# Expert rows of a mixture layer in 16 blocks of 256 and 7 blocks of 128 rows

## The chip, the core and the metric

One Trainium2 chip, one of its cores. A program of the core runs on five engines, each with an instruction stream of its own: TensorE (PE, matrix products; its weight loads are shown apart as PEld), VectorE (DVE), ScalarE (ACT), GpSimd (POOL) and SyncE (SP, which here only issues DMAs). They meet through semaphores. The metric is the device time of one execution in microseconds, from a median over runs; the profile shows one further execution.

## The reference, cut to what matters

One transformer layer on 2 x 1024 tokens of width 512: layer norm, an attention whose keys are chosen by an index branch (128 for each query), and beside it a mixture of 8 experts of which each token uses 2. The change concerns the mixture:

```python
E, TOP_K, D, M = 8, 2, 512, 1792
router_probs = jax.nn.softmax(x_flat @ gate_w, axis=-1)
topk_w, topk_idx = jax.lax.top_k(router_probs, TOP_K)
topk_w = topk_w / jnp.sum(topk_w, axis=-1, keepdims=True)
idx_flat = topk_idx.reshape(-1)
sort_idx = jnp.argsort(idx_flat)
x_rep_sort = jnp.take(x_flat, sort_idx // TOP_K, axis=0)
group_sizes = jnp.bincount(idx_flat, length=E).astype(jnp.int32)
h = jax.lax.ragged_dot(x_rep_sort, w1, group_sizes)
h = jax.nn.silu(h) * jax.lax.ragged_dot(x_rep_sort, w3, group_sizes)
out_sort = jax.lax.ragged_dot(h, w2, group_sizes)
# back to token order, times topk_w, summed over the two; then x + attention + mixture
```

How many of the 4096 rows (2048 tokens, two experts each) go to which expert is known only when the kernel runs.

## The kernel before

**Stages.** For each of the two batches: projections, then the index branch with its choice of keys; then, batch by batch, attention heads two at a time and the output projection; then the experts; then a sum. All engines meet at a barrier (L435) between stages.

**Products in three.** Each fp32 product is three matmuls: both operands are split into a high part and a rest (`_hi`, `_lo`), and `three` (L438 to L442) issues hi x hi, hi x lo, lo x hi into one PSUM bank. So each tile that enters a product is first copied to `_hi` by ScalarE and subtracted to `_lo` by VectorE or GpSimd.

**Routing** (`route_start`, `route_ranks`, `route_end`, L909 to L969) runs on VectorE around the second batch's index branch. Its links each wait for the one before (`link`). It finds each token's two experts, counts rows by expert, and gives each expert as many blocks of 256 rows as its count needs. The static number of blocks is what any split of 4096 rows over 8 experts can need: `NBLK = (4096 - 8) // 256 + 8 = 23`. `owner` says which expert a block belongs to, `slots` which row of `xs_d` a token's row goes to. `xs_d` is filled with zeros by SP in the first stage (L503) and gets the rows by indirect DMAs during the first batch's attention.

**The expert stage.** 23 blocks of `BLK` = 256 rows, each with `KM` = 14 chunks of 128 of the 1792 inner columns, in a loop over blocks (the last one behind the loop). For each chunk TensorE does

- `up` (L1745 on): 24 matmuls with the chunk's gate and up weights `wgu` as the stationary operand and the block's transposed rows `xeT` as the moving one, 256 columns; gate in columns 0 to 255 of a PSUM bank, up in the rest
- `down_rows`: for each of the block's two tiles of 128 rows three matmuls of 512 columns, stationary `hT`, moving `wdn`

in the order `up(m + 1)`, `down(m)`; behind `down` of chunk 8 (`NEXT_ROWS`) the next block's rows are transposed (`turn_rows`, L1738, two tiles of four 128 x 128 transposes), and the next block's `up(0)` stands before this block's `down(13)`. Between them, for each chunk:

- ScalarE: `sg` = silu (L840), `hT_hi` (L842), `wgu_hi` of chunk m + 2 (L848), `wdn_hi` of chunk m + 1 (L858); behind chunks 9 and 10 a tile `xeT_hi` of the next block (L834); at the block's end the eviction `ye` of two PSUM banks (L867) and its DMA to `ys_d` (L869)
- VectorE: `hf` = silu x up (L1306), `hT_lo` (L1308), `wgu_lo` of chunk m + 2 (L1015), behind chunks 9 and 10 `xeT_lo` (L1298)
- GpSimd: `wdn_lo` (L1504)
- SP: reads the block's owner (`value_load`), and for each chunk loads 768 KB of weights into one of 7 buffers `we` (L481) as soon as the `_lo` parts of the chunk seven before are made; in the eighth chunk also the next block's rows `xe` (L484)

`wgu`, `wdn`, `hT`, `hf`, `sg` have two buffers each. `xeT` has two halves, chosen by the block's parity through a register.

**The end.** GpSimd gathers each token's two rows from `ys_d`, VectorE weighs and adds them.

## Time and profile before

| what | value |
|---|---|
| median of the runs (2 runs, 3591.78 to 3592.47) | 3592.12 us |
| the profiled execution's own time | 3590.4 us |
| its span, first to last instruction | 3588.5 us |
| mean granted TensorE clock | 0.946 |
| busy share of the span: PE, PEld, DVE, ACT, POOL | 89%, 79%, 61%, 48%, 39% |
| the chain that ended last: PE, DVE, issue, ACT, POOL, DMA | 72%, 11%, 9%, 3%, 2%, 1% |
| last transposes of rows in the expert stage, first ones | 3454.28, 2136.66 us |
| last block's eviction `ye` begins | 3534.00 us |

How to read it: the page cuts the span into stages only by its 40 slices; a share of the whole span says little about one stage. The expert stage takes from 2136.66 to 3534, 39% of the span. A matmul's duration in the trace is longer than the time until the next one starts, since they are pipelined; how fast TensorE goes is seen from start to start. The chain that ended last says at each moment what the kernel waited for.

### The profile page before, as it was taken

The page shows a single profiled execution, that of the slowest core. Times are in us where ns is not written, and L with a number is a line of the kernel's source. Part 1 is how long each engine was busy: PE and PEld are TensorE (multiplying, and loading weights), DVE is VectorE, ACT ScalarE, POOL GpSimd, SP SyncE. Part 2 cuts the span into 40 slices and gives each one's busy share as a digit, 9 for nine tenths or more (in the row PEclk, how much of TensorE's full clock was granted, in tenths as well). Part 3 has the DMA queues.
Part 4 walks back from the last instruction along what each step waited for, and adds up shares of the span by engine and source line. Part 5 has one row for each costly group of instructions (what it writes and reads, how often), then busy time and mean ns, then how long its engine had stood idle before and what let it go on. Part 6 is the DMA issues. An engine that isn't in the chain of part 4 may idle for free.

```text
span 3588.5 us, 60779 instructions
## 1 busy us (share of the span) xinstructions
PE 3203.1 (89%) x19240; PEld 2839.4 (79%) x19240; DVE 2195.9 (61%) x4120; ACT 1718.0 (48%) x3254; POOL 1390.6 (39%) x1130
## 2 busy tenths in 40 slices
PE   5796367769999998999999889999999999999993
PEld 5585346658888877788888779999999999999993
DVE  4698988878888883465555324545454545454544
ACT  3453223335555552355555425555555555555552
POOL 3452233323434342333333324344434444444445
PEclk8898678879999999999999999999999999999997
DMA  6201020021111115200000255555556565555556
GB/s 222 89 18 44 9 87 13 12 95 45 51 39 59 42 53 198 77 24 33 24 28 24 78 211 197 199 198 197 204 191 206 193 207 192 204 195 207 191 200 226
DMA packets 122081, 429.22 MB, mean 120 GB/s; under 512 B 13088, under 2 KB 20256, under 8 KB 119840
## 3 DMA queue, kind: packets, MB, share of 16 engines
q1 hardware_dynamic: 102000, 374.43, 30.2%
q0 software_dynamic: 6848, 29.36, 2.2%
q10 hardware_dynamic: 13168, 24.65, 1.9%
q8 instruction: 30, 0.49, 0.1%
q14 instruction: 35, 0.29, 0.0%
HBM read 353.95 MB, written 74.45 MB: 119 GB/s over the span
## 4 chain that ended last, share of the span: by engine, by line
PE 72%; DVE 11%; issue 9%; ACT 3%; POOL 2%; DMA 1%; DVEq 1%; SPq 0%; POOLq 0%; ACTq 0%
PE banks L440 24%; PE banks L441 23%; PE banks L442 23%; DVE m L986 2%; PE banks L1670 2%; DVE acc L994 2%; DVE PT_lo L1224 1%; DVE probs L1207 1%; ACT banks L697 1%; DVE acc L1125 1%; PE banks L1738 1%; POOL ow_lo L1488 1%; POOL g_a L1512 0%; DMA we<-in_we 0%; POOL g_b L1512 0%
## 5 line engine op out<-in xcount | busy, mean ns | idle before, releaser
L1504 POOL TENSOR_TENSOR wdn_lo<-we,wdn_hi 128x512 fp32r<-128x512 f32 x322 | 571.6, 1775 | 837.8 <-ACT wdn_hi L858 837.8
L440 PE MATMUL banks<-xeT_hi,wgu_hi 128*128 (+1 forms) x2576 | 730.1, 283 | 1.5 <-DVE xeT_lo L1298 1.5
L442 PE MATMUL banks<-xeT_hi,wgu_lo 128*128 (+1 forms) x2576 | 729.7, 283 | 0.0
L441 PE MATMUL banks<-xeT_lo,wgu_hi 128*128 (+1 forms) x2576 | 729.6, 283 | 0.0
L1442 POOL TENSOR_SCALAR probs<-probs,rinv 128x128 f32<-128x128 f32 (+6 forms) x224 | 349.5, 1568 | 688.7 <-DVE rinv L1213 688.7
L440 PEld LDWEIGHTS banks<-xeT_hi,wgu_hi 128*128 128x128 f32 x2576 | 494.1, 192 | 14.9 <-issue 1.9
L1015 DVE TENSOR_TENSOR wgu_lo<-we,wgu_hi 128x1024 fp32r<-128x1024 f32 x324 | 397.2, 1226 | 175.9 <-ACT wgu_hi L848 167.9
L441 PEld LDWEIGHTS banks<-xeT_lo,wgu_hi 128*128 128x128 f32 x2576 | 494.2, 192 | 11.6
L442 PEld LDWEIGHTS banks<-xeT_hi,wgu_lo 128*128 128x128 f32 x2576 | 494.1, 192 | 0.0
L1306 DVE TENSOR_TENSOR hf<-banks,sg 128x256 f32<-128x256 f32 x322 | 136.8, 425 | 373.8 <-ACT sg L840 373.8
L848 ACT ACTIVATE wgu_hi<-we 128x1024 fp32r<-128x1024 f32 x322 | 335.5, 1042 | 0.0
L840 ACT ACTIVATE sg<-banks 128x256 f32<-128x256 f32 x322 | 123.3, 383 | 440.7 <-PE banks L442 440.6
L1207 DVE CUSTOM_DVE_ANT_0 probs<-banks,acc 128x128 f32<-128x128 f32 (+7 forms) x256 | 192.2, 751 | 174.6 <-PE banks L442 174.1
L766 ACT ACTIVATE PT_hi<-banks 128x512 fp32r<-128x512 f32 (+3 forms) x384 | 187.7, 489 | 204.9 <-PE banks L1670 204.1
L440 PE MATMUL banks<-wdn_hi,hT_hi 128*128 128x512 f32 x644 | 254.8, 396 | 0.5 <-DVE hT_lo L1308 0.5
L441 PE MATMUL banks<-wdn_lo,hT_hi 128*128 128x512 f32 x644 | 254.5, 395 | 0.0
L442 PE MATMUL banks<-wdn_hi,hT_lo 128*128 128x512 f32 x644 | 250.6, 389 | 0.0
L1224 DVE TENSOR_TENSOR PT_lo<-banks,PT_hi 128x512 fp32r<-128x512 f32 (+3 forms) x384 | 208.4, 550 | 67.8 <-ACT PT_hi L766 67.2
L1308 DVE TENSOR_TENSOR hT_lo<-hf,hT_hi 128x256 fp32r<-128x256 f32 x322 | 137.4, 427 | 155.8 <-ACT hT_hi L842 155.8
L724 ACT ACTIVATE probs<-probs,nmax 128x128 f32<-128x128 f32 (+7 forms) x256 | 198.2, 774 | 66.6 <-DVE nmax L1207 66.4
L1125 DVE SCALAR_TENSOR_TENSOR acc<-banks,iw,acc 128x256 f32<-128x256 f32 (+6 forms) x224 | 190.4, 881 | 51.8 <-ACT banks L697 49.7
L697 ACT ACTIVATE banks<-banks 128x256 f32<-128x256 f32 (+6 forms) x224 | 154.0, 689 | 122.8 <-PE banks L442 120.5
(250 smaller groups left out, 7784.7 us busy)
## 6 DMA issues: line engine op xcount, KB each, us to landing
we<-in_we SPq DMA_DIRECT2D x324, 768.0 KB, 4.2
oT_d<-oT SPq DMA_DIRECT2D x64, 256.0 KB, 2.1
oT_raw<-oT_d SPq DMA_DIRECT2D x32, 512.0 KB, 3.4
xs_d<-zero SPq DMA_DIRECT2D x23, 512.0 KB, 5.5
xe<-xs_d SPq DMA_DIRECT2D x23, 512.0 KB, 5.6
ys_d<-ye ACTq DMA_DIRECT2D x23, 512.0 KB, 4.8
wh_raw<-in_wh SPq DMA_DIRECT2D x32, 320.0 KB, 2.9
ow_raw<-in_ow SPq DMA_DIRECT2D x32, 256.0 KB, 3.5
```

What stands on the lines that cost most here:

```text
L440: pe.matmul(out, left[0], right[0], start=start, stop=False, skip_group_check=True)
L441: pe.matmul(out, left[0], right[1], start=False, stop=False, skip_group_check=True)
L442: return pe.matmul(out, left[1], right[0], start=False, stop=stop, skip_group_check=True)
L697: act.activation(scores_psum(r, EXT[i]), scores_psum(r, EXT[i]), ACT.Relu).then_inc(relu_ok.sem, relu_ok.step)
L724: act.activation(a, a, ACT.Exp, bias=nmax[:, i:i + 1], scale=-1.0, accum_out=row_sum[:, i:i + 1]).then_inc(exps.sem, exps.step)
L848: act.activation(wgu[0][:, m % 2, :], we[:, r, 0:2 * D], ACT.Copy).then_inc(wguhi_ok.sem, wguhi_ok.step)
L1015: dve.tensor_tensor(wgu[1][:, q, :], we[:, r, 0:2 * D], plain(wgu[0][:, q, :]), ALU.subtract).then_inc(wgulo_ok.sem, wgulo_ok.step)
L1125: dve.scalar_tensor_tensor(a, scores_psum(r, EXT[i]), iw[:, i, bass.ds(h, 1)], a, ALU.mult, ALU.add).then_inc(acc_ok.sem, acc_ok.step)
L1207: dve.tensor_tensor_reduce(probs[:, OFF[i]:OFF[i + 1]], scores_psum(i % 2, EXT[i]), acc[:, OFF[i]:OFF[i + 1]], -SCALE, 3.0e38, ALU.add, AL ...
L1224: dve.tensor_tensor(PT[1][:, jj % 3, lo:512], banks[:, shared_bank(u, o), lo:512], plain(PT[0][:, jj % 3, lo:512]), ALU.subtract).then_inc ...
L1442: pool.tensor_scalar(a, a, rinv[:, i:i + 1], None, ALU.mult).then_inc(p_norm.sem, p_norm.step)
L1504: pool.tensor_tensor(wdn[1][:, 1 - q, :], we[:, (m + 1) % NWR, 2 * D:], plain(wdn[0][:, 1 - q, :]), ALU.subtract).then_inc(wdnlo_ok.sem, w ...
```

## The change

The rows are counted in units of 128: `UNITS = (4096 - 8) // 128 + 8 = 39` are what any split can need. They are made up of 16 blocks of 256 (`NPAIR`) and 7 of 128 (`NSINGLE`): 23 blocks again. `xs_d` and `ys_d` have 39 x 128 rows instead of 46 x 128, pairs first, then singles. The blocks run in groups of pair, pair, single (`GROUP`), seven times, with two pairs behind (`TAIL`); the loop's body is a group now, on each engine, and was one block. GpSimd's loop, which works on `wdn` alone, stays.

In a single block every step with a row dimension is half as wide: `sg`, `hf`, `hT_hi`, `hT_lo`, the moving operand of `up`, one tile instead of two in `down_rows`, `turn_rows`, `xeT` and `ye`. Steps on weights keep their size, and so does the weights' DMA. In `turn_rows` the wait for the tile's own predecessor becomes one wait for all tiles before the block.

Routing gives each expert as many pairs as leave at most 128 of its rows over, and a single for those; where the 16 pairs or the 7 singles run out, rows go to the other kind. That takes more links in `route_end`.

The first lines are constants, `block_number` and the two beside it are new; of the engines' parts the core stands here.

```diff
 BLK = 256
-NBLK = (2 * T - NE) // BLK + NE
-ROWS = NBLK * BLK
+UNITS = (2 * T - NE) // P + NE
+NPAIR = T // P
+NSINGLE = UNITS - 2 * NPAIR
+NBLK = NPAIR + NSINGLE
+ROWS = UNITS * P
+UNITS_MAX = T // P
...
+GROUP = (2, 2, 1)
+GROUP_TILES = sum(GROUP)
+GROUPS = NSINGLE
+TAIL = NPAIR - 2 * NSINGLE
+def block_number(it, j):
+    return it * len(GROUP) + j
+def first_tile(it, j):
+    return it * GROUP_TILES + sum(GROUP[:j])
...
-        xs_blk = xs_d.rearrange("(k a p) d -> k p a d", p=P, a=2)
-        ys_blk = ys_d.rearrange("(k a p) d -> k p a d", p=P, a=2)
+        xs_pair = xs_d[0:NPAIR * BLK].rearrange("(k a p) d -> k p a d", p=P, a=2)
+        ys_pair = ys_d[0:NPAIR * BLK].rearrange("(k a p) d -> k p a d", p=P, a=2)
+        xs_one = xs_d[NPAIR * BLK:].rearrange("(k p) d -> k p d", p=P)
+        ys_one = ys_d[NPAIR * BLK:].rearrange("(k p) d -> k p d", p=P)
...
+            def block_owner(it, j):
+
+                n = it * 2 + j if j < 2 else it + NPAIR
+                cell = owner[0:1, n:n + 1] if isinstance(n, int) else owner[0:1, bass.ds(n, 1)]
+                return sp.value_load(cell, min_val=0, max_val=NE - 1)
+
+            def block_rows(it, j):
+
+                if GROUP[j] == 2:
+                    sp.dma_start(xe[:], xs_pair[it * 2 + j]).then_inc(xe_in.sem, xe_in.step)
+                else:
+                    sp.dma_start(xe[:, 0, :], xs_one[it]).then_inc(xe_in.sem, xe_in.step)
+
+            def block_loads(it, j, expert, chunks, last):
...
-                    with sp.Fori(0, NBLK) as k:
-                        sp.dma_start(xs_blk[k], zero[:]).then_inc(zero_out.sem, zero_out.step)
+                    with sp.Fori(0, NPAIR) as k:
+                        sp.dma_start(xs_pair[k], zero[:]).then_inc(zero_out.sem, zero_out.step)
+                    with sp.Fori(0, NSINGLE) as k:
+                        sp.dma_start(xs_one[k], zero[:, 0, :]).then_inc(zero_out.sem, zero_out.step)
...
-            with sp.Fori(1, NBLK - 1) as k:
-                expert = sp.value_load(owner[0:1, bass.ds(k, 1)], min_val=0, max_val=NE - 1)
-                block_loads(k, expert, range(KM), False)
-            expert = sp.value_load(owner[0:1, NBLK - 1:NBLK], min_val=0, max_val=NE - 1)
-            block_loads(NBLK - 1, expert, range(KM), True)
+            block_loads(0, 0, expert, range(NWR, KM), False)
+            for j in range(1, len(GROUP)):
+                block_loads(0, j, block_owner(0, j), range(KM), False)
+            with sp.Fori(1, GROUPS) as it:
+                for j in range(len(GROUP)):
+                    block_loads(it, j, block_owner(it, j), range(KM), False)
+            for j in range(TAIL):
+                block_loads(GROUPS, j, block_owner(GROUPS, j), range(KM), j == TAIL - 1)
...
-            def inner(k, m):
-                c, q = k * KM + m, m % 2
+            def inner(it, j, m):
+                c, q, n = block_number(it, j) * KM + m, m % 2, GROUP[j] * P
                 act.wait_ge(gu_full.sem, gu_full.at(c))
-                act.activation(sg[:, q, :], banks[:, 2 + q, 0:BLK], ACT.Silu).then_inc(silu_ok.sem, silu_ok.step)
+                act.activation(sg[:, q, 0:n], banks[:, 2 + q, 0:n], ACT.Silu).then_inc(silu_ok.sem, silu_ok.step)
                 act.wait_ge(h_ok.sem, h_ok.at(c))
-                act.activation(hT[0][:, q, :], hf[:, q, :], ACT.Copy).then_inc(hhi_ok.sem, hhi_ok.step)
-
+                act.activation(hT[0][:, q, 0:n], hf[:, q, 0:n], ACT.Copy).then_inc(hhi_ok.sem, hhi_ok.step)
...
-                act.activation(ye[:], banks[:, 6:8, :], ACT.Copy).then_inc(ye_ok.sem, ye_ok.step)
-                act.wait_ge(ye_ok.sem, ye_ok.at(k))
-                act.dma_start(ys_blk[k], ye[:]).then_inc(ye_out.sem, ye_out.step)
+                if GROUP[j] == 2:
+                    act.activation(ye[:], banks[:, 6:8, :], ACT.Copy).then_inc(ye_ok.sem, ye_ok.step)
+                    act.wait_ge(ye_ok.sem, ye_ok.at(k))
+                    act.dma_start(ys_pair[it * 2 + j], ye[:]).then_inc(ye_out.sem, ye_out.step)
+                else:
+                    act.activation(ye[:, 0, :], banks[:, 6, :], ACT.Copy).then_inc(ye_ok.sem, ye_ok.step)
+                    act.wait_ge(ye_ok.sem, ye_ok.at(k))
+                    act.dma_start(ys_one[it], ye[:, 0, :]).then_inc(ye_out.sem, ye_out.step)
...
-                link(dve.tensor_tensor(r_cnt[:], over(src[:, NTT - 1, :].unsqueeze(2), [P, NE, NE]), over(lim8[:].unsqueeze(1), [P, NE, NE]), ALU.is_gt))
-                link(dve.tensor_reduce(r_n[:, 0, :], r_cnt[:], AX.X, ALU.add))
-                link(dve.tensor_copy(r_n[:, 1, :], r_n[:, 0, :]))
+                shape = [P, NE, UNITS_MAX]
+                link(dve.tensor_tensor(r_cnt[:], over(src[:, NTT - 1, :].unsqueeze(2), shape), over(limits[:].unsqueeze(1), shape), ALU.is_gt))
+                by_two = r_cnt[:].rearrange("p e (h two) -> p e h two", two=2)
+                link(dve.tensor_reduce(r_n[:, 0, 0, :], by_two[:, :, :, 1], AX.X, ALU.add))
+                link(dve.tensor_reduce(r_n[:, 0, 1, :], r_cnt[:], AX.X, ALU.add))
+                link(dve.tensor_copy(r_n[:, 1], r_n[:, 0]))
                 at, to, w = 1, 2, 1
                 while w < NE:
-                    link(dve.tensor_copy(r_n[:, to, 0:w], r_n[:, at, 0:w]))
-                    link(dve.tensor_tensor(r_n[:, to, w:], r_n[:, at, w:], r_n[:, at, 0:NE - w], ALU.add))
+                    link(dve.tensor_copy(r_n[:, to, :, 0:w], r_n[:, at, :, 0:w]))
+                    link(dve.tensor_tensor(r_n[:, to, :, w:], r_n[:, at, :, w:], r_n[:, at, :, 0:NE - w], ALU.add))
                     at, to, w = to, at, 2 * w
-                link(dve.tensor_tensor(r_ow[:], over(iotab[:].unsqueeze(2), [P, NBLK, NE]), over(r_n[:, at, :].unsqueeze(1), [P, NBLK, NE]), ALU.is_ge))
+                link(dve.tensor_tensor(r_x[:], r_n[:, at], r_n[:, 0], ALU.subtract))
+                link(dve.tensor_scalar(r_x[:, 0, :], r_x[:, 0, :], float(NPAIR), None, ALU.min))
+                link(dve.tensor_scalar(r_end[:, 0, :], r_n[:, at, 0, :], float(NPAIR), None, ALU.min))
+                link(dve.scalar_tensor_tensor(r_end[:, 1, :], r_end[:, 0, :], -2.0, r_n[:, at, 1, :], ALU.mult, ALU.add))
+                link(dve.scalar_tensor_tensor(r_x[:, 1, :], r_x[:, 0, :], -2.0, r_x[:, 1, :], ALU.mult, ALU.add))
+                for lo, n, ends in ((0, NPAIR, 0), (NPAIR, NSINGLE, 1)):
+                    link(dve.tensor_tensor(r_ow[:, lo:lo + n], over(iotab[:, 0:n].unsqueeze(2), [P, n, NE]),
+                                           over(r_end[:, ends, :].unsqueeze(1), [P, n, NE]), ALU.is_ge))
                 link(dve.tensor_reduce(r_of[:], r_ow[:], AX.X, ALU.add))
                 link(dve.tensor_scalar(r_of[:], r_of[:], float(NE - 1), None, ALU.min))
                 link(dve.tensor_copy(owner[:], r_of[0:1, :]))
-                link(dve.tensor_tensor(r_n[:, to, :], r_n[:, at, :], r_n[:, 0, :], ALU.subtract))
-                link(dve.tensor_scalar(r_n[:, to, :], r_n[:, to, :], float(BLK), None, ALU.mult))
-                link(dve.tensor_tensor(dst[:], r_rank[:], over(r_n[:, to, :].unsqueeze(1), full), ALU.add))
+                link(dve.tensor_tensor(r_lim[:], r_end[:, 0, :], r_x[:, 0, :], ALU.subtract))
+                link(dve.scalar_tensor_tensor(r_far[:], r_lim[:], -2.0, r_x[:, 1, :], ALU.mult, ALU.add))
+                link(dve.scalar_tensor_tensor(r_far[:], r_x[:, 0, :], -2.0, r_far[:], ALU.mult, ALU.add))
+                link(dve.tensor_scalar(r_far[:], r_far[:], 2.0 * NPAIR, float(P), ALU.add, ALU.mult))
+                link(dve.tensor_scalar(r_end[:, 1, :], r_x[:, 1, :], float(NSINGLE), float(-P * (NSINGLE + 2)), ALU.is_ge, ALU.mult))
+                link(dve.tensor_tensor(r_far[:], r_far[:], r_end[:, 1, :], ALU.add))
+                link(dve.tensor_scalar(r_lim[:], r_lim[:], float(BLK), None, ALU.mult))
+                link(dve.tensor_scalar(r_x[:, 0, :], r_x[:, 0, :], float(BLK), None, ALU.mult))
+                link(dve.tensor_copy(dst[:], r_rank[:]))
                 link(dve.tensor_tensor(dst[:, 1:, :], dst[:, 1:, :], src[:, 0:NTT - 1, :], ALU.add))
+                link(dve.tensor_tensor(r_ge[:], dst[:], over(r_lim[:].unsqueeze(1), full), ALU.is_ge))
+                link(dve.tensor_tensor(r_ge[:], r_ge[:], over(r_far[:].unsqueeze(1), full), ALU.mult))
+                link(dve.tensor_tensor(dst[:], dst[:], r_ge[:], ALU.add))
+                link(dve.tensor_tensor(dst[:], dst[:], over(r_x[:, 0, :].unsqueeze(1), full), ALU.add))
...
-            def turn_rows(k):
-                pe.wait_ge(xe_in.sem, xe_in.at(k))
-                for a in range(2):
-                    pe.wait_ge(xelo_ok.sem, xelo_ok.at(k * 2 + a, 2))
+            def turn_rows(it, j):
+                pe.wait_ge(xe_in.sem, xe_in.at(block_number(it, j)))
+                pe.wait_ge(xelo_ok.sem, xelo_ok.at(first_tile(it, j), 1))
+                for a in range(GROUP[j]):
...
-                        last = three(pe, banks[:, 2 + q, w * BLK:w * BLK + BLK], cut(wgu, slice(None), q, slice(w * D + c * P, w * D + c * P + P)),
-                                     cut(xeT, slice(None), at(half + c)), c == 0, c == KD - 1)
+                        last = three(pe, banks[:, 2 + q, w * BLK:w * BLK + n], cut(wgu, slice(None), q, slice(w * D + c * P, w * D + c * P + P)),
+                                     cut(xeT, slice(None), at(half + c), slice(0, n)), c == 0, c == KD - 1)
...
-                for a in range(2):
+                for a in range(GROUP[j]):
                     last = three(pe, banks[:, 6 + a, :], cut(hT, slice(None), q, slice(a * P, a * P + P)), cut(wdn, slice(None), q), m == 0, m == KM - 1)
...
-            with pe.Fori(0, NBLK - 1) as k:
-                products(k, False)
-            products(NBLK - 1, True)
+            with pe.Fori(0, GROUPS) as it:
+                for j in range(len(GROUP)):
+                    products(it, j, False)
+            for j in range(TAIL):
+                products(GROUPS, j, j == TAIL - 1)
```

## Rows read from the trace of the kernel before

**Rows 1.** Stretches: window, us, engines busy (count), clock, DMA share, GB/s
```profile
1600.00:1700.00 100.00, 99.34 (x584) 85.90 (x583) 59.37 (x139) 54.95 (x114) 36.36 (x25) 1.00 0.08 27
2200.00:2700.00 500.00, 500.00 (x3537) 469.77 (x3536) 250.61 (x364) 279.38 (x489) 204.19 (x117) 1.00 0.58 200
```

**Rows 2.** Chain of waits in order of time, expert stage: start us, us, what
```profile
2183.36 0.87 PE banks L1738 x8
...
3454.28 0.87 PE banks L1738 x8
```

**Rows 3.** Timeline of TensorE, a wide chunk: start us, us, line, operation
```profile
2700.93 0.40 PE L440 MATMUL banks<-wdn_hi,hT_hi 128*128 128x512 f32 x1
...
2702.31 0.28 PE L440 MATMUL banks<-xeT_hi,wgu_hi 128*128 x1
...
2705.18 0.40 PE L440 MATMUL banks<-wdn_hi,hT_hi 128*128 128x512 f32 x1
...
2706.57 0.28 PE L440 MATMUL banks<-xeT_hi,wgu_hi 128*128 x1
```

**Rows 4.** Timeline of TensorE in attention, matmuls of 128 columns
```profile
1237.98 0.22 PE L440 MATMUL banks<-kT_hi,qn_hi 128*128 128x128 f32 x1
1238.05 0.27 PE L441 MATMUL banks<-kT_lo,qn_hi 128*128 128x128 f32 x1
...
1238.60 0.28 PE L440 MATMUL banks<-wh_hi,ckvT_hi 128*128 128x128 f32 x1
...
1241.28 0.33 PE L440 MATMUL banks<-kT_hi,qn_hi 128*128 128x256 f32 x1
```

**Rows 5.** Timeline of ScalarE, VectorE and GpSimd in that chunk
```profile
2701.12 0.38 ACT L840 ACTIVATE sg<-banks 128x256 f32<-128x256 f32 x1 [1.49 <-PE banks L442]
...
2703.27 0.61 ACT L858 ACTIVATE wdn_hi<-we 128x512 fp32r<-128x512 f32 x1
...
2703.40 1.23 DVE L1015 TENSOR_TENSOR wgu_lo<-we,wgu_hi 128x1024 fp32r<-128x1024 f32 x1 [0.52 <-ACT wgu_hi L848]
...
2703.96 1.81 POOL L1504 TENSOR_TENSOR wdn_lo<-we,wdn_hi 128x512 fp32r<-128x512 f32 x1 [2.45 <-ACT wdn_hi L858]
```

**Rows 6.** Groups by line and form: count | busy us, mean ns | idle
```profile
L766 ACT ACTIVATE PT_hi<-banks 128x128 fp32r<-128x128 f32 x64 | 17.1, 267 | 21.3 <-PE banks L1670 21.3
...
L1224 DVE TENSOR_TENSOR PT_lo<-banks,PT_hi 128x128 fp32r<-128x128 f32 x64 | 18.3, 286 | 20.0 <-ACT PT_hi L766 20.0
```

**Rows 7.** Timeline of ScalarE at a block's end
```profile
2206.33 1.01 ACT L867 ACTIVATE ye<-banks 128x1024 f32<-128x1024 f32 x1
...
2208.89 0.37 ACT L840 ACTIVATE sg<-banks 128x256 f32<-128x256 f32 x1
```

**Rows 8.** DMA issues: line, count, KB each, median us from issue to landing
```profile
we<-in_we SPq DMA_DIRECT2D x324, 768.0 KB, 4.2
```

**Rows 9.** Chain of waits in order of time, end of the second index branch
```profile
758.76 0.17 DVE r_n L954
758.92 0.02 issue
...
762.18 0.30 DVE r_mk L967
```

**Rows 10.** Timeline of SyncE's queue, end of the first stage
```profile
81.99 0.84 SPq L508 DMA_DIRECT2D wi_raw<-in_wi  x2
113.59 0.33 SPq L510 DMA_DIRECT2D idx_c<-in_idx_c  x1
```

**Rows 11.** DMA queues, 2136 to 3534: packets, MB, share of 16 engines
```profile
q8 instruction: 7, 0.11, 0.0%
```

**Rows 12.** Timeline of TensorE, expert stage's start; in brackets idle time before
```profile
2136.66 1.97 PE L1738 MATMUL banks<-ident,xe 128*128 128x128 f32 x8 [14.07 <-ACTq L435]
...
2140.48 0.41 PE L441 MATMUL banks<-xeT_lo,wgu_hi 128*128 128x256 f32 x1
2140.69 0.41 PE L442 MATMUL banks<-xeT_hi,wgu_lo 128*128 128x256 f32 x1
```

More of the change, by code:

```diff
@@ L162, in build @@
         iota8 = place("iota8", [P, NE])
-        lim8 = place("lim8", [P, NE])
-        iotab = place("iotab", [P, NBLK])
+        limits = place("limits", [P, UNITS_MAX])
+        iotab = place("iotab", [P, NPAIR])
         BATCH = cursor[0]
@@ L573, in _ @@
                 if b == B - 1:
-                    expert = sp.value_load(owner[0:1, 0:1], min_val=0, max_val=NE - 1)
-                    sp.dma_start(xe[:], xs_blk[0]).then_inc(xe_in.sem, xe_in.step)
-                    block_loads(0, expert, range(NWR), False)
+                    expert = block_owner(0, 0)
+                    block_rows(0, 0)
+                    block_loads(0, 0, expert, range(NWR), False)
                 if b < B - 1:
@@ L1292, in _, with tile_lo @@
                 barrier(dve, 5 + 2 * b)
-            def rows_lo(k, halves=(0, 1)):
-                for a in halves:
-                    dve.wait_ge(xehi_ok.sem, xehi_ok.at(k * 2 + a))
-                    dve.tensor_tensor(xeT[1][:, parity(k), a * P:a * P + P], banks[:, a, :].rearrange("p (k t) -> p k t", k=KD),
-                                                  plain(xeT[0][:, parity(k), a * P:a * P + P]), ALU.subtract).then_inc(xelo_ok.sem, xelo_ok.step)
-            def chunks(k, last):
+            def tile_lo(it, j, a):
+                half = parity(block_number(it, j))
+                dve.wait_ge(xehi_ok.sem, xehi_ok.at(first_tile(it, j) + a))
+                dve.tensor_tensor(xeT[1][:, half, a * P:a * P + P], banks[:, a, :].rearrange("p (k t) -> p k t", k=KD),
+                                              plain(xeT[0][:, half, a * P:a * P + P]), ALU.subtract).then_inc(xelo_ok.sem, xelo_ok.step)
@@ L1302, in chunks @@
+            def chunks(it, j, last):
+                n, after = GROUP[j] * P, following(it, j)
                 for m in range(KM):
-                    c, q = k * KM + m, m % 2
+                    c, q = block_number(it, j) * KM + m, m % 2
                     dve.wait_ge(silu_ok.sem, silu_ok.at(c))
                     dve.wait_ge(hlo_ok.sem, hlo_ok.at(c, 2))
-                    dve.tensor_tensor(hf[:, q, :], banks[:, 2 + q, BLK:2 * BLK], sg[:, q, :], ALU.mult).then_inc(h_ok.sem, h_ok.step)
+                    dve.tensor_tensor(hf[:, q, 0:n], banks[:, 2 + q, BLK:BLK + n], sg[:, q, 0:n], ALU.mult).then_inc(h_ok.sem, h_ok.step)
@@ L1313, in _ @@
-            rows_lo(0)
-            with dve.Fori(0, NBLK - 1) as k:
-                chunks(k, False)
-            chunks(NBLK - 1, True)
+                    if not last and 0 < m - NEXT_ROWS <= GROUP[after[1]]:
+                        tile_lo(*after, m - NEXT_ROWS - 1)
+            for a in range(GROUP[0]):
+                tile_lo(0, 0, a)
+            with dve.Fori(0, GROUPS) as it:
+                for j in range(len(GROUP)):
+                    chunks(it, j, False)
+            for j in range(TAIL):
+                chunks(GROUPS, j, j == TAIL - 1)
@@ L1778, in _ @@
+            for j in range(TAIL):
+                products(GROUPS, j, j == TAIL - 1)
             barrier(pe, 8)
```

104 lines of the change are left out of this document (55 added, 49 removed).

## The prediction

> **What bounds the kernel now.** After the page I read the busy times by stretch of time: they show which engine sets which stage. In 1600 to 1700 (attention) and again in 2200 to 2700 (the expert blocks) TensorE is busy all the time, at a granted clock of 1.00, while VectorE, ScalarE and GpSimd are each at about half [rows 1]. All that the change touches lies in the expert stage, apart from the routing arithmetic and the clearing of `xs_d`.
>
> The chain of waits in order of time gives the period of that stage: the eight transposes of a block's rows come at 2183.36 and, 21 blocks later, at 3454.28 [rows 2]. (3454.28 - 2183.36) / 21 = 60.52 us for a block, with 0.87 us of transposes in it, so (60.52 - 0.87) / 14 = 4.26 us for each of its 14 chunks. The matmul timeline of one chunk agrees: six `down` matmuls of 512 columns start at 2700.93, the next 24 `up` matmuls of 256 columns at 2702.31, the next `down` at 2705.18 [rows 3]. So a `down` matmul takes 1.38 / 6 = 0.230 us and an `up` matmul 2.87 / 24 = 0.119 us, one behind the other with no hole between chunks or blocks. What shortens TensorE's list here shortens the kernel, until another engine comes last.
>
> **What the change does to TensorE's list.** Seven of 23 blocks (one in three, j = 2 of the group) shrink from 256 to 128 rows. That is 7 x 14 = 98 chunks and 7 row tiles.
>
> `down`: three matmuls instead of six (the loop over a has one turn), still 512 columns wide. 98 x 3 x 0.230 = 67.6 us less.
>
> `up`: still 24 matmuls, with 128 columns instead of 256. Half the columns isn't half the time. The value projections in attention have this form and the same order of left and right operands: 24 matmuls of 128 columns from 1238.60 to 1241.28 [rows 4], so 2.68 / 24 = 0.112 us each. Against 4.26 - 1.38 = 2.88 us that is 0.20 us less in a chunk, 98 x 0.20 = 19.6 us. I take this value: same shape, same engine state, sustained over 24 in a row. The bounds are 0.119 us (nothing gained: the expert operands are addressed through registers, which the row doesn't have) and 0.07 us (a run's first narrow matmul lets the next start after 1238.05 - 1237.98, the others don't [rows 4]).
>
> The Trainium skill (TensorE: Matmul & The Clock Gate, section Back-to-back issue gap) states about 81 ns for a sustained matmul of 128 columns with its weight load. The trace disagrees with 0.112 us; by the page `up` would take 1.94 us in a narrow chunk and the gain on it would be 92 us in place of 19.6.
>
> Transposes: 7 tiles x 4 x 0.87 / 8 us = 3.0 us less.
>
> Together a narrow chunk is 2.68 + 0.69 = 3.37 us, and the stage is 67.6 + 19.6 + 3.0 = 90.2 us shorter, if TensorE stays the one that comes last.
>
> **Whether the others can follow at 3.37 us.** The tight chain is the one for the next but one chunk's weights: `silu` of chunk m, `hf`, `hT_hi`, `wgu_hi` on ScalarE, `wgu_lo` on VectorE, then `up` of chunk m + 2. In a wide chunk it runs from 2701.12 to 2703.40 + 1.23 = 2704.63 [rows 5], 3.51 us, and `up` of m + 2 starts at 2706.57 [rows 3]: 5.45 us after the `silu`, where the matmuls between are 1.38 + 2.88 + 1.38 = 5.64, so it sees 0.19 less than they take. In a narrow block it has 0.69 + 2.68 + 0.69 - 0.19 = 3.87 us. Even without any saving, 3.51 fits, with 0.36 us left. Three of its steps get narrower: ScalarE's PSUM copy of 128 columns takes 0.27 us and VectorE's subtraction 0.29 [rows 6], against 0.38 to 0.43 for 256, some 0.12 us each. That leaves 0.72 us. ScalarE's work for a chunk, from `silu` to the end of `wdn_hi`, is 2703.27 + 0.61 - 2701.12 = 2.76 us, and GpSimd's `wdn_lo` 1.81 us [rows 5]: both under 3.37.
>
> At a block's end ScalarE also evicts `ye` and issues its DMA: 2.56 us from the start of `ye` to the next `silu` [rows 7]. On entering a narrow block the two `silu` lie 1.38 + 2.68 = 4.06 us apart, and ScalarE has 2.15 us (to the start of `wdn_hi`) - 0.36 + 2.56 = 4.35 us to do: 0.29 us late, inside the 0.72. I cost this at nothing; without narrower steps it would be 0.65 - 0.36 = 0.29 us at 7 places, 2 us.
>
> Weights: a chunk still loads 768 KB, now every 3.37 us. The load lands 4.2 us after its issue [rows 8] and seven buffers cover several chunks; DMA is busy 0.58 of the time at 200 GB/s [rows 1], so about 0.58 x 4.26 / 3.37 = 0.73 in a narrow block. No cost. `xe` and `ye` of narrow blocks are half as large and stay hidden.
>
> **What it adds.** The routing chain on VectorE gets longer: one more reduction, five links for the two kinds of ends, one more comparison for owners, eight links where two stood for the offsets, and six wide ones where two stood. That is 13 short and 4 wide links. They lie on the chain that ended last: a short one takes 0.17 + 0.02 us, a wide one 0.30 + 0.02 [rows 9]. 13 x 0.19 + 4 x 0.32 = 3.8, with the doubled comparison 4 us more. Bounds: 3 to 6.
>
> Clearing `xs_d` moves 15% fewer bytes; the queue that does it is done at 81.99 and then stands until 113.59 [rows 10], so this gives nothing.
>
> Code: TensorE's loop body grows from one block to three. In the whole expert stage one of the two instruction queues, by its bytes TensorE's, fetched 7 packets, 0.11 MB [rows 11]: by that size one pass over the body and one over the last block, and none for the rounds between. Whether a body nearly three times as long is still held, no row shows. There are six jumps back. Below: nothing. Above: at each a whole transfer on the path, 4.2 us [rows 8], 25 us. I take nothing: before the jump stand the next block's first 24 `up` matmuls, 2.88 us of work that the array still does meanwhile.
>
> **The sum.** The profiled execution took 3590.4 us, 1.7 below the median of 3592.1. 3590.4 - 90.2 + 4 = 3504.2; beside the median, 3506 us.
>
> **The rivals.**
> 1. The loop body is fetched anew and the fetch shows. For it: the growth from about 0.06 MB to nearly three times that, and the packets above. Against: the matmuls ahead of the jump, and straight code costs nothing (the first pass shows no hole in the period). It counts from where it leaves the forecast's own range, 9 us, 1.5 us at a jump, up to the 25 us: 3515 to 3531. Beside it, the Trainium skill (Runtime: NRT & Kernel Launch, section Instruction fetch mechanics) gives TensorE's instruction buffer 128 KiB, 2048 instructions, and says that a jump to what lies outside it waits for a fetch; the body would have over 2400, matmuls and weight loads alone. No run here shows a loop of that size yet.
> 2. `up` doesn't get shorter at all, since its operands are addressed through registers: 19.6 us fewer, 3525. Against: wide matmuls so addressed take the 0.119 us above [rows 3], with no hole between them.
> 3. The chain through ScalarE and VectorE comes last in narrow blocks. It spans two chunks, so x us beyond the 0.72 cost x / 2 a chunk: 20 us need a chain 1.1 us longer than worked out. 3510 to 3530.
> 4. The other side: TensorE's clock falls in narrow blocks, where the array does less per matmul. At the lower level an `up` matmul takes 2140.69 - 2140.48 = 0.21 us [rows 12], 1.8 times as long. A narrow chunk would take about 1.8 x 3.37 = 6.0 us, 2.7 more: 98 x 2.7 = 260 us on top, 3770. It decides from a third of the narrow chunks on, where the 0.89 us that each saves are used up; at 60% it is slower by 2%. Against: that level stands just behind the 14.07 us for which TensorE had been idle [rows 12], and at unbroken work the clock is 1.00 [rows 1].
> 5. Narrow matmuls run at the array's pace of 0.07 us. Then a chunk's matmuls are 1.68 + 0.69 and the chain of the weights sets (3.15 + 0.19 + 1.68) / 2 = 2.5 us: 98 x 1.75 = 171 us less, 3422. Beside it, the skill's 81 ns would give about 3433. Against: 24 narrow matmuls in a row at 0.112.
>
> **Chances.** Forecast 0.70 (its own range 3497 to 3514: the routing's bounds, 0.002 us either way on the narrow pitch), rival 1 0.11, rival 2 0.06, rival 3 0.05, rival 4 0.04, rival 5 0.04. 2%, about what a measurement of this kernel can tell from no change, is 3520. Faster by more: 0.70, 0.05 of rival 1, 0.02 of rival 3, 0.04 of rival 5, 0.81. Within: 0.06 + 0.06 + 0.03 = 0.15. Slower: 0.04. The range 3497 to 3528 leaves out rivals 4 and 5 and the ends of the others.
>
> **What would show it.** In the profile after: wide blocks with a chunk period of 4.26 us, narrow ones with 3.37; `up` in narrow blocks at 0.112 us; no wait of TensorE inside a block; a group of three blocks lasting about 60.1 + 60.5 + 48 us. Rival 1 shows as holes at one block border in three and more packets in the instruction queue; rival 3 as TensorE waiting for `wgu_lo`; rival 4 as a granted clock below 1.00 in every third block. The forecast is wrong if a narrow chunk takes over 3.5 us.

## The result: 3535.72 us, 1.6% faster, with the jump back of TensorE's loop in the open

The changed kernel takes 3535.72 us (3535.22 to 3536.23) against 3592.12: a ratio of 0.984, 95% interval 0.9824 to 0.9856. The forecast was 3506. Of 86 us 56 came. The profiled execution took 3536.23 us.

The page of the changed kernel: span, busy time by engine, and from its third part the queue that fetches instructions (packets, MB, share of 16 engines).

```profile
span 3534.4 us, 59696 instructions
...
PE 3123.1 (88%) x18918; PEld 2769.4 (78%) x18918; DVE 2171.5 (61%) x4130; ACT 1691.3 (48%) x3247; POOL 1390.5 (39%) x1130
...
q8 instruction: 112, 1.84, 0.2%
```

The other engines' shares are where they were. The instruction queue is not: from 2139 to 3480 it moved 89 packets, where before it moved 7 in the whole expert stage [rows 11].

First what came out as worked out. TensorE's timeline in a narrow block (start us, us, line, operation), the first `down` matmul of two chunks in a row:

```profile
2276.35 0.45 PE L472 MATMUL banks<-wdn_hi,hT_hi 128*128 128x512 f32 x1
...
2279.74 0.44 PE L472 MATMUL banks<-wdn_hi,hT_hi 128*128 128x512 f32 x1
```

3.39 us for a narrow chunk, 3.37 forecast; wide chunks are as before [rows 3]. But the stage itself, from its first transposes to the last block's eviction (timeline, then chain of waits):

```profile
2141.75 1.97 PE L1821 MATMUL banks<-ident,xe 128*128 128x128 f32 x8 [13.59 <-ACTq L467]
```

```profile
3478.47 1.03 ACT ye L917
```

is 3478.47 - 2141.75 = 1336.7 us, 60.6 less than the 1397.3 of before, and not 90.2. The waits of TensorE in this stage (who waited for whom: us in total, times, longest) say where 20 us of it are:

```profile
PE banks L472 <- DVE wgu_lo L1094: 19.9, 6, 3.8
```

Six waits, and six is the number of jumps back. The first of them in TensorE's timeline:

```profile
2318.50 0.39 PE L474 MATMUL banks<-wdn_hi,hT_lo 128*128 128x512 f32 x1
2322.63 0.38 PE L472 MATMUL banks<-xeT_hi,wgu_hi 128*128 x1 [3.74 <-DVE wgu_lo L1094]
2322.85 0.28 PE L473 MATMUL banks<-xeT_lo,wgu_hi 128*128 x1
...
2323.51 0.41 PE L472 MATMUL banks<-xeT_hi,wgu_hi 128*128 x1
2323.72 0.41 PE L473 MATMUL banks<-xeT_lo,wgu_hi 128*128 x1
```

Two things are to be seen. The last `down` matmul ahead of the jump starts at 2318.50, the first matmul behind it at 2322.63: 4.13 us where 0.23 is usual. The six take 4.13, 3.36, 4.15, 3.38, 3.99 and 3.26 us, 22.3 - 6 x 0.23 = 20.9 us too much. And from 2323.51 on an `up` matmul takes 0.21 us: the granted clock is 0.50, the lower level, 1.2 GHz, for 13 to 17 matmuls behind five of the six holes. That is 7.4 us more. Together 28.3 us of the 29.6 that the stage lacks against the forecast's 90.2. The clock just behind the first hole (window, us, engines, clock, DMA share, GB/s):

```profile
2324.00:2326.00 2.00, 2.00 (x11) 2.00 (x11) 0.00 (x0) 0.00 (x0) 0.00 (x0) 0.50 0.88 312
```

The releaser that the row names misleads. The `wgu_lo` which this `up` needs had ended at 2317.78, ahead of the hole; the one named, from 2320.50 on, belongs to the next chunk. What came late was TensorE's own code, as the following runs show.

### The profile page after: what moved, and what is told of

Its sections match the earlier page's. It is cut to its first block, busy times and chain, and to the rows that moved or that the text cites. A ratio compares the mean times of both kernels' runs of the same rounds, so it can differ in the third digit from the quotient of the medians.

```text
span 3534.4 us, 59696 instructions
## 1 busy us (share of the span) xinstructions
PE 3123.1 (88%) x18918; PEld 2769.4 (78%) x18918; DVE 2171.5 (61%) x4130; ACT 1691.3 (48%) x3247; POOL 1390.5 (39%) x1130
## 4 chain that ended last, share of the span: by engine, by line
PE 70%; DVE 12%; issue 9%; ACT 3%; DMA 2%; POOL 1%; DVEq 1%; SPq 0%; POOLq 0%; ACTq 0%
PE banks L472 23%; PE banks L473 22%; PE banks L474 22%; DVE m L1065 2%; PE banks L1753 2%; DVE acc L1073 2%; DVE PT_lo L1303 1%; DVE acc L1204 1%; DVE probs L1286 1%; ACT banks L746 1%; POOL ow_lo L1571 1%; PE banks L1821 1%; DMA g_b<-ys_d,slots 1%; DVE scaled L1190 0%; DMA we<-in_we 0%
## 5 line engine op out<-in xcount | busy, mean ns | idle before, releaser
L1386 DVE TENSOR_TENSOR hf<-banks,sg 128x256 f32<-128x256 f32 (+1 forms) x322 | 123.9, 385 | 339.8 <-ACT sg L888 339.8
L888 ACT ACTIVATE sg<-banks 128x256 f32<-128x256 f32 (+1 forms) x322 | 113.0, 351 | 423.8 <-PE banks L474 423.7
L472 PE MATMUL banks<-wdn_hi,hT_hi 128*128 128x512 f32 x546 | 221.3, 405 | 0.5 <-DVE hT_lo L1388 0.5
L473 PE MATMUL banks<-wdn_lo,hT_hi 128*128 128x512 f32 x546 | 215.9, 395 | 0.0
L1388 DVE TENSOR_TENSOR hT_lo<-hf,hT_hi 128x256 fp32r<-128x256 f32 (+1 forms) x322 | 126.2, 392 | 145.2 <-ACT hT_hi L890 145.2
L474 PE MATMUL banks<-wdn_hi,hT_lo 128*128 128x512 f32 x546 | 213.4, 391 | 0.0
```

Source lines behind the costliest of these rows:

```text
L472: pe.matmul(out, left[0], right[0], start=start, stop=False, skip_group_check=True)
L473: pe.matmul(out, left[0], right[1], start=False, stop=False, skip_group_check=True)
L474: return pe.matmul(out, left[1], right[0], start=False, stop=stop, skip_group_check=True)
```

## Is it the jump, and whose

**Theory A**: TensorE's loop body of three blocks no longer stays with the engine, and each jump back waits for a fetch. **Rival B**: the other engines' longer loops, or late weights. **Rival C**: the border between a narrow and a wide block.

In the program's own instruction list TensorE's body has 927 instructions before the change (a matmul and its weight load are two) and 2,662 after it.

### TensorE's seven rounds written out

```diff
-            with pe.Fori(0, GROUPS) as it:
+            for it in range(GROUPS):
                 for j in range(len(GROUP)):
                     products(it, j, False)
```

> The changed kernel, with TensorE's seven rounds over a group written out one behind the other: no jump back on TensorE; the other engines keep their loops, and every instruction does what it did. Theory A (TensorE's loop body of three blocks, some 2,700 instructions, is fetched anew at each of the six jumps back, and the array stands meanwhile): the six holes and the low clock behind them go, 20.9 + 7.4 us, so about 3507 us. Rival B (the holes belong to the other engines' longer loops, or to weights that come late at the group's border): they stay, about 3536. Rival C (they belong to the border between a narrow and a wide block): they stay too, 3536.

Measured: 3506.21 us (3505.69 to 3506.73), ratio 0.9761 (0.9741 to 0.9781). The border of narrow and wide at the same place:

```profile
2317.93 0.39 PE L474 MATMUL banks<-wdn_hi,hT_lo 128*128 128x512 f32 x1
2318.16 0.28 PE L472 MATMUL banks<-xeT_hi,wgu_hi 128*128 128x256 f32 x1
```

0.23 us, no hole; ScalarE, VectorE and SyncE kept their long loops. B and C fall. That is the forecast's sum to 0.2 us, and not by errors that cancel: the expert stage is 1307.8 us, 89.6 shorter than before, where 90.2 were forecast. So its other terms hold, and the miss, 29.5 us, is the jumps. From 2139 to 3455 the instruction queue still moves 77 packets, against 89: straight code is fetched too, but ahead of need.

### One block in every loop: wide blocks first, narrow ones behind

```diff
-GROUP = (2, 2, 1)
+GROUP = (2, 1)
...
 def block_number(it, j):
-    return it * len(GROUP) + j
+    return it + j * NPAIR
...
+            with pe.Fori(0, NPAIR - 1) as it:
+                products(it, 0, False)
+            products(NPAIR - 1, 0, False)
+            with pe.Fori(0, NSINGLE - 1) as it:
+                products(it, 1, False)
+            products(NSINGLE - 1, 1, True)
```

The other engines' loops are cut in the same way.

> The changed kernel, with the 16 wide blocks first and the 7 narrow ones behind, so that every engine's loop holds one block again, as before (15 rounds over a wide block, one wide block written out, 6 rounds over a narrow one, one written out). Theory A: no body over some 930 instructions of TensorE, so no holes at any of the 21 jumps: 3506 to 3508 us. Rival B, if other engines' loops are at fault: 3506 too, since all loops are short here. Rival C: one border between the kinds is left in place of 13, so about 3512 with a hole there. The forecast's own sum without its loop code gives 3506.

Measured: 3504.70 us (3503.59 to 3506.13), ratio 0.9756 (0.974 to 0.9773); from 2139 to 3450 the instruction queue moves 13 packets in place of 89. This beats both kernels; from the written-out one it can't be told apart.

### The kernel before, with two and three blocks in TensorE's body

```diff
-            with pe.Fori(0, NBLK - 1) as k:
-                products(k, False)
-            products(NBLK - 1, True)
+            with pe.Fori(0, 7) as it:
+                for j in range(3):
+                    products(it * 3 + j, False)
+            for k in range(21, NBLK):
+                products(k, k == NBLK - 1)
```

With two blocks it is the same edit with 11 rounds of two, and one block behind.

> The kernel before, with TensorE's loop over the blocks taken three blocks at a time (7 rounds, the last two blocks behind): same instructions in the same order, no narrow block, and the other engines loop over one block as before. Theory A: six jumps back to a body of about 2,750 instructions, each a hole of about 3.5 us and some 1.2 us of low clock: 3592 + 28 = 3620 us. Rivals B and C: no hole, 3592.

> The kernel before, with TensorE's loop taken two blocks at a time (11 rounds, the last block behind): a body of about 1,830 instructions and ten jumps back. Theory A says only that a body that fits costs nothing. If what fits is 2,048 instructions, as the Trainium skill has it (Runtime: NRT & Kernel Launch, section Instruction fetch mechanics): 3592 us and no instruction packets in the rounds. If less fits: ten holes of 4.7 us, 3639. Rivals B and C: 3592.

Measured: 3603.90 us with three (1.0033, 1.0022 to 1.0044), 3606.11 with two (1.0038, 1.0023 to 1.0054). Holes at every jump, six and ten, with no narrow block anywhere: A again. But both sizes were missed. A body of two blocks, 1,818 instructions, is fetched anew too. The Trainium skill (Runtime: NRT & Kernel Launch, section Instruction fetch mechanics) gives TensorE room for 2,048; for a loop the runs don't bear that out. And the holes, start to start, are 1.3 to 2.2 us here, with no fall of the clock: a jump costs 14.3 / 10 = 1.4 us with two blocks and 12.1 / 6 = 2.0 with three, against 29.5 / 6 = 4.9 in the changed kernel. The first jump with two blocks:

```profile
2266.74 0.39 PE L442 MATMUL banks<-wdn_hi,hT_lo 128*128 128x512 f32 x1
2268.27 0.38 PE L440 MATMUL banks<-xeT_hi,wgu_hi 128*128 128x256 f32 x1 [1.14 <-issue]
```

So length says, as far as these runs go, whether a jump costs, and something else how much.

## What sets the price of a jump

The instruction packet of each jump can be placed to 0.1 us in the view of the DMA queues. In the changed kernel, 2319.70 to 2319.80 (packets, MB, share of 16 engines):

```profile
q8 instruction: 1, 0.02, 60.1%
```

The first matmul behind it comes 2.8 us later, and this is much the same everywhere. What differs is where the packet stands against the last matmul ahead of the jump:

| kernel (first hole) | last matmul starts | packet | next matmul starts |
|---|---|---|---|
| changed | 2318.50 | 2319.7 | 2322.63 |
| before, two blocks in the body | 2266.74 | 2265.4 | 2268.27 |
| changed, an eighth of the weights | 2316.29 | 2315.1 | 2317.97 |
| changed, jump behind the `up` matmuls | 2487.06 | 2487.6 | 2490.31 |

The packets come around the end of a chunk's weight load: in the changed kernel the queue of the loads takes 77% of the DMA engines' time from 2318.5 to 2319.0, 33% in the next half microsecond, 0.6% in the one with the packet. In narrow blocks these loads follow each other more closely, and the one at the block's end is later against TensorE's list. The list's own waits don't hold the fetch up: the last one ahead of the first jump, for `hT_lo`, is over at 2315.89, 3.9 us before the packet.

Three theories. **D1**: what stands ahead of the jump covers the fetch, and three narrow `down` matmuls cover little. **D2**: the fetch waits behind the weight load in flight. **D3**: TensorE doesn't read ahead.

### The jump moved behind the 24 up matmuls

```diff
+            with pe.Fori(0, GROUPS - 1) as it:
+                down_rows(it, len(GROUP) - 1, KM - 1)
+                for j in range(len(GROUP) - 1):
+                    products(it + 1, j, False)
+                steps(it + 1, len(GROUP) - 1)
```

`steps` is `products` without the last `down`; the first group stands ahead of the loop.

> The changed kernel, with TensorE's jump back moved: it stands behind the next block's first 24 up matmuls and ahead of the last three down matmuls of the narrow block (first group written out, five jumps back). In the profiles so far the instruction packet of a jump comes just as a weight load of the chunk ends, and the next matmul starts about 3.0 us behind that packet; the last down matmuls started 1.0 us ahead of it in the changed kernel, 1.5 us behind it in the kernel before with two blocks in its body. D1 (cover: TensorE reads ahead through the list, and the hole is 3 us less what still stands ahead of the jump; three narrow-block down matmuls are 0.69 us, 24 wide up matmuls 2.86): holes of about 0.3 us, 3508. D2 (queue: the fetch stands behind the weight load in flight, so the packet comes at the load's end wherever the jump is): the hole is now ahead of the down matmuls and ends at the same time, so it is about 4 us, with the low clock behind it: 5 x 4.9, 3530. D3 (TensorE doesn't read ahead at all): 3.0 us and a little, 5 x 4.2, 3527.

Measured: 3530.72 us (3530.58 to 3530.86).

```profile
2487.06 0.28 PE L474 MATMUL banks<-xeT_hi,wgu_lo 128*128 x1
2490.31 0.49 PE L472 MATMUL banks<-wdn_hi,hT_hi 128*128 128x512 f32 x1 [2.97 <-issue]
```

The hole moved with the jump and is nearly as long, 3.25 to 3.59 us at five jumps, although 2.86 us of matmuls stand right ahead of it. D1 falls. By the time (24.5 us over the written-out kernel, 4.9 a jump) D2 is met, and D3 with 3527 is not far; by the hole's length D3, "3.0 us and a little", is nearer than D2's 4 us. Nor does the packet stand where D2 has it: it comes at 2487.6, and the queue of the loads still has all the engines at 2487.90 to 2488.00 (packets, MB, share of 16 engines):

```profile
q1 hardware_dynamic: 7, 0.04, 102.4%
```

So this run doesn't decide between D2 and D3.

### An eighth of the weights

```diff
-                    sp.dma_start(we[:, r, :], io["we"][expert * KM + m]).then_inc(we_in[r].sem, we_in[r].step)
+                    if isinstance(it, int) and it == 0 and j == 0:
+                        sp.dma_start(we[:, r, :], io["we"][expert * KM + m]).then_inc(we_in[r].sem, we_in[r].step)
+                    else:
+                        sp.dma_start(we[:, r, 0:192], io["we"][expert * KM + m][:, 0:192]).then_inc(we_in[r].sem, we_in[r].step)
```

> The changed kernel, but from the second block on each chunk loads an eighth of its weights (192 of 1,536 columns, 96 KB in place of 768); the rest of the buffer keeps what the first block left there, so the outputs are others. TensorE's list and its jump back are those of the changed kernel. D2 (the fetch stands behind the weight load): the packet comes as soon as TensorE reaches the jump, the holes shrink to 3.0 us less what it reads ahead, 1.5 to 2.2 us, and the clock doesn't fall behind them: 3506 + 6 x 1.9 = 3517. D1 and D3 (cover alone sets the hole): they stay at 3.3 to 4.1 us with the clock's fall, 3535. If the weights themselves were what is late at the jump, there would be no hole at all: 3507.

Measured: 3516.47 us (3515.93 to 3517.00).

```profile
2316.29 0.39 PE L474 MATMUL banks<-wdn_hi,hT_lo 128*128 128x512 f32 x1
2317.97 0.38 PE L472 MATMUL banks<-xeT_hi,wgu_hi 128*128 x1 [1.30 <-issue]
```

TensorE's list is unchanged, the holes shrink to 1.58 to 2.17 us, and the clock falls behind one of six. At the first jump the packet now stands 1.2 us ahead of the last matmul's start, where it stood 1.2 us behind it. So TensorE does read ahead past that matmul, against D3, and the weight traffic delays the fetch, by 2.0 us in the mean of the six jumps. That it does so as a queue on the same DMA engines is argued from the packets' place, and the packet within a load above doesn't fit its simplest form; no run shows the order within an engine.

### The same body, begun one block later, and moved in the list

```diff
+            products(0, 0, False)
+            with pe.Fori(0, GROUPS) as it:
+                products(it, 1, False)
+                products(it, 2, False)
+                products(it + 1, 0, False)
+            products(GROUPS, 1, True)
```

> The changed kernel, with TensorE's loop begun one block later: the first wide block written out, then seven rounds of wide, narrow, wide, the last block behind. Body as long as before, six jumps back too, but each stands behind a wide block's six down matmuls and ahead of a wide block. Both D1 and D2 expect holes as in the kernel before with a long body, 1.3 to 1.9 us, and no fall of the clock: 3506 + 6 x 1.6 = 3516. If the length of the body alone set the price (theory A as first put, 4.7 us a jump): 3535.

Measured: 3557.74 us (3554.98 to 3560.49), a plain miss of 42 us.

```profile
2379.09 0.39 PE L474 MATMUL banks<-wdn_hi,hT_lo 128*128 128x512 f32 x1
2381.48 0.38 PE L472 MATMUL banks<-xeT_hi,wgu_hi 128*128 x1 [2.00 <-issue]
2381.70 0.28 PE L473 MATMUL banks<-xeT_lo,wgu_hi 128*128 x1
2385.48 0.58 PE L474 MATMUL banks<-xeT_hi,wgu_lo 128*128 x1 [3.50 <-issue]
```

Each jump has two holes: the expected one of 1.5 to 2.4 us, then two matmuls, then one of 3.8 to 4.8 behind a second packet (at 2383.1), and the low clock for some 21 matmuls. The code comes in pieces, it seems, and the loop began at a piece's last instructions. The next run writes one round of an earlier loop out, which only moves this body 98 instructions on.

> As the kernel with TensorE's loop begun one block later (3557.7 us), with one round of an earlier loop (two heads' output rows of the second batch, 98 instructions) written out, so that the same loop body lies 98 instructions further in the list. With the loop begun one block later, every jump back had two holes: one of 1.5 to 2.4 us, then two matmuls, then another of 3.8 to 4.8 us behind a packet of its own. Theory E (fetches come in pieces, and there the loop's first instructions were the last of a piece, so the next piece had to be fetched with nothing to do meanwhile): moved by 98 instructions the second hole goes, one of 1.5 to 2.4 is left, 3506 + 6 x 1.7 = 3516. Rival (the second hole belongs to the order of the blocks, or to the next chunk's weights): two holes stay, 3557.

Measured: 3517.04 us (3516.74 to 3517.34), one hole of 1.5 to 2.2 us at each jump. The first one:

```profile
2377.20 0.39 PE L474 MATMUL banks<-wdn_hi,hT_lo 128*128 128x512 f32 x1
2378.74 0.38 PE L472 MATMUL banks<-xeT_hi,wgu_hi 128*128 x1 [1.16 <-issue]
2378.95 0.28 PE L473 MATMUL banks<-xeT_lo,wgu_hi 128*128 x1
2379.07 0.28 PE L474 MATMUL banks<-xeT_hi,wgu_lo 128*128 x1
```

Theory E is borne out: 40.7 us hung on where the loop begins in the list, and the stage needs 89 packets where it needed 95, one less at each of the six jumps. In the changed kernel's stage 89 packets move 1.46 MB, 16.4 KB each. The Trainium skill (Runtime: NRT & Kernel Launch, section Instruction fetch mechanics) has pieces of 16 KiB, 256 instructions; the trace agrees in size.

## How long a loop may be

With the wide blocks first, TensorE's narrow loop was taken two blocks at a time (`products(it * 2, 1, False)`, `products(it * 2 + 1, 1, False)`, three rounds): 1,632 instructions.

> The changed kernel with the wide blocks first and the narrow ones behind, TensorE taking the narrow ones two at a time: a body of about 1,670 instructions, two jumps back. A body of one wide block, about 912, was held; one of two, about 1,830, was fetched anew with some 9 packets a round. If what is held reaches 1,670: 3505 us and no packets in those rounds. If not: a hole of 3 to 4 us at two jumps, 3513, and some 8 packets a round.

Measured: 3506.40 us (3505.97 to 3506.83), no hole, and no instruction packet from 3201 to 3403, while the second and third round run: held. Then the same body, moved in the list so that it lies over 8 pieces and not 7:

> As the kernel with wide blocks first and narrow ones two at a time (3506 us, the narrow body of 1,632 instructions held), with the last three wide blocks and one round of an earlier loop written out, so that the same narrow body lies 1,868 instructions further in the list. Counted in pieces of 256 instructions (16 KiB: the Trainium skill, Runtime: NRT & Kernel Launch, section Instruction fetch mechanics), with the piece border that the loop begun one block later shows just behind its first instructions, the body lay over 7 pieces there and lies over 8 here; the body of two wide blocks that was fetched anew lay over 8. If a loop is held up to 7 pieces: two holes of 3 to 4 us, with packets in each round, 3512. If it is held by its length alone (more than 1,632, less than 1,818): no holes, 3505.

Measured: 3657.92 us (3656.40 to 3659.43), slower than before the change (1.0183, 1.0154 to 1.0213). Holes at both jumps, 3.93 and 3.75 us, packets in each round: held at one place and fetched anew at another, with the same length. The Trainium skill (Runtime: NRT & Kernel Launch, section Instruction fetch mechanics) gives TensorE 128 KiB, refilled in blocks of 16 KiB, which makes 8 pieces by our estimate; the runs fit that if one of the 8 is for the piece ahead, which is argued and not shown. But two holes are not 152 us, and this too was missed, by 146 us. The busy time by stretch (window, us, engines, clock, DMA share, GB/s) before the first hole, behind it, and later:

```profile
3190.00:3214.00 24.00, 24.00 (x195) 23.01 (x194) 13.37 (x22) 14.89 (x29) 12.56 (x8) 1.00 0.66 226
3240.00:3300.00 60.00, 60.00 (x256) 57.28 (x256) 17.32 (x29) 19.05 (x37) 17.57 (x10) 0.50 0.34 119
...
3370.00:3385.00 15.00, 15.00 (x122) 14.42 (x121) 7.26 (x13) 8.30 (x17) 6.72 (x5) 1.00 0.54 177
```

TensorE works without a break and yet at clock 0.50 from 3219.0 to 3369.2, 150 us, and as long behind the second jump. A narrow chunk takes 6.40 us there in place of 3.38. This is rival 4 of the forecast, with another trigger.

## One hole without any fetch

In the kernel with the wide blocks first, one wait more at one block's start (`held`), for the last wide block or for the second narrow one; for the latter TensorE's first two narrow blocks are also written out ahead of their loop:

```diff
-            def products(it, j, last):
+            def products(it, j, last, held=False):
+                if held:
+                    pe.wait_ge(wdnlo_ok.sem, wdnlo_ok.at(block_number(it, j) * KM + 1))
```

> The changed kernel with the wide blocks first and the narrow ones behind (3504.7 us), with one wait more: at the start of the last wide block TensorE waits for GpSimd's wdn_lo of that block's second chunk, which comes some 5 us after the last down matmul. One hole of about 5 us, no fetch in it, wide matmuls behind it. In the runs so far a hole of 3.3 to 4.8 us ahead of a wide block was followed by the lower clock for 14 to 22 up matmuls and no longer. F1 (how long the clock stays low goes by what follows the hole): 5 us and 2 us on top, 3512. F2 (it goes by the fetches of the body): no fall of the clock, 3510.

> The same wait at the start of the second narrow block: one hole of about 5 us, no fetch in it, narrow matmuls behind it. In the kernel with the narrow body that lies over 8 pieces the clock stayed at the lower level for 150 us behind each jump, 24 narrow chunks at 6.40 us in place of 3.38. F1 (a single hole ahead of narrow matmuls keeps the clock low that long, whatever made it): 3504.7 + 5 + 24 x 3.02 = 3582. F2 (the fetches did it): 3510.

Measured: 3514.22 us (3513.55 to 3514.89) ahead of wide matmuls, 3581.43 (3580.30 to 3583.45) ahead of narrow ones, as F1 had it. The holes are alike:

```profile
3059.38 0.39 PE L471 MATMUL banks<-wdn_hi,hT_lo 128*128 128x512 f32 x1
3064.31 0.58 PE L469 MATMUL banks<-xeT_hi,wgu_hi 128*128 128x256 f32 x1 [4.55 <-POOL wdn_lo L1585]
```

```profile
3166.71 0.40 PE L471 MATMUL banks<-wdn_hi,hT_lo 128*128 128x512 f32 x1
3171.80 0.48 PE L469 MATMUL banks<-xeT_hi,wgu_hi 128*128 128x128 f32 x1 [4.69 <-POOL wdn_lo L1585]
```

Behind the wide one the clock is back at 3069, after 21 `up` matmuls, and behind the narrow one long after (windows again, first of the wide one, then of the narrow one):

```profile
3064.00:3069.00 5.00, 4.69 (x22) 4.69 (x23) 0.00 (x0) 0.00 (x0) 0.26 (x1) 0.51 0.56 200
3070.00:3090.00 20.00, 20.00 (x144) 18.85 (x143) 10.27 (x15) 10.97 (x19) 7.88 (x5) 1.00 0.45 153
```

```profile
3140.00:3166.00 26.00, 26.00 (x213) 24.99 (x211) 14.60 (x24) 16.20 (x31) 13.13 (x8) 1.00 0.67 221
3175.00:3315.00 140.00, 140.00 (x592) 133.51 (x592) 39.90 (x67) 46.36 (x90) 37.06 (x22) 0.50 0.36 123
3325.00:3345.00 20.00, 20.00 (x162) 19.16 (x161) 11.11 (x18) 12.53 (x25) 9.72 (x6) 1.00 0.67 227
```

There it stays low from 3171.80 to 3321.3 in unbroken narrow work. A hole of 5 us costs 77 us there and 9.5 ahead of a wide block. No fetch stands in either hole, so F2 falls. Why the low clock ends when it does is left open. In the changed kernel every hole stands ahead of a wide block, so it paid 1.2 us a hole for its clock and not some 70.

## Why the prediction was wrong, step by step

**Right.** TensorE stays the bound; `down`, `up` at 0.112 us and the transposes: 3.39 us a narrow chunk for 3.37. No wait in narrow blocks, so the chain through ScalarE and VectorE keeps up and the late `sg` stays in its slack. The DMA share in narrow blocks, read with the wide ones first, is 0.67 (0.73 worked out). Rivals 2, 3 and 5 fall with this. The written-out kernel, which leaves only the jumps out, takes 3506.2 us. Routing too: the chain of waits runs from `r_cnt` to the end of `slots`, before the change

```profile
758.04 0.24 DVE r_cnt L949
...
763.47 0.19 DVE slots L969
```

and after it

```profile
759.76 0.30 DVE r_cnt L1007
...
769.29 0.19 DVE slots L1048
```

that is 5.62 us and 9.72, 4.1 more, forecast 4.

**Wrong: "Code ... I take nothing".** The reason was that 24 `up` matmuls stand ahead of the jump, "2.88 us of work that the array still does meanwhile". This cover isn't there: with the jump right behind those matmuls the hole was still 3.25 us and more. TensorE does read ahead, but in the changed kernel the packet came 0.4 to 1.4 us after the last matmul had started; with an eighth of the weights it came ahead of it. So the term taken as nothing was 29.5 us, 4.9 a jump. Its upper bound, 25 us from one whole transfer of 4.2 us at each jump, covers the holes alone (3.0 to 3.9 us beyond the usual pitch, 20.9 in all) and leaves out the clock, 1.2 us a hole more, although [rows 12] showed the lower level behind a longer idle time. So the sum passed the bound.

**Rival 1 was what happened**, at a chance of 0.11, and beyond the 3531 at which its range ended, for the clock's sake. Both arguments against it were weak: straight code is fetched ahead and says nothing of a jump, and the cover was assumed and not read. The argument for it, the packets of [rows 11] and a body three times as long, was the one that decides. The Trainium skill (Runtime: NRT & Kernel Launch, section Instruction fetch mechanics) pointed the same way with its 2,048 instructions; the runs agree for 2,662 and draw the line lower, between 1,632 and 1,818 or below, by the place in the list.

**Rival 4** did not come in the changed kernel, but narrow blocks carry it: 6.0 us a narrow chunk at the low clock were worked out, 6.40 measured. It needs a hole ahead of narrow work.

Redone, the two terms named for the forecast's own range give about 3500 to 3513 and not 3497 to 3514; nothing hangs on it.

**Open.** 1.3 us of the stage's 29.6. Whether the fetch queues behind weights on one DMA engine, or is slowed otherwise.

## What to carry to other kernels

Count the instructions of a loop body before making it longer: TensorE held 927 here and, well placed, 1,632; from 1,818 on each jump back cost 1.4 to 4.9 us, more where the weight traffic made the fetch late, and 8.6 us where the loop began at the end of a piece (51.5 us over 6 jumps). Where a body must hold two kinds of blocks, give each kind its own short loop, or write the rounds out on the one engine that sets the time. And a narrow matmul is cheap only at full clock: ahead of narrow work avoid every hole of some microseconds, since one of 5 us cost 77.

## What the runs showed of the hardware that was not expected

- The next matmul starts 2.6 to 3.1 us after the instruction packet that a jump fetches, with all the weights or an eighth of them; the weights set when the packet comes (in the mean 1.1 us ahead of the last matmul's start or 0.9 behind it).
- 98 instructions of displacement of the same loop were worth 40.7 us, and a displacement of a loop that had fitted turned 3506 us into 3658.
- The time at the lower clock behind a hole of about 5 us was 4.6 us with 256-column `up` matmuls and 149.5 us with 128-column ones, at unbroken work in both.
